# TensorE products that nobody reads, in the leads of two attentions, behind the early far scores and in the last stage of a two-layer transformer

## The edit

Matmuls whose results are not read are added on TensorE: three behind each item of the full attention's lead and one behind each item of the relative attention's lead (into `pO`, which the first values overwrite later), one behind each early far score (into `pG`), and, in the end stage, two behind each of the first 15 rectifications (into `pS[0]`, once its features are taken). The outputs are unchanged.

```diff
@@ full_attention_stage, TensorE
+            def keep_busy(times):
+                for i in range(times):
+                    nc.tensor.matmul(pO[:, :], first["QS"][0][0:SROWS, 0, 0:P], first["KS"][0][0:SROWS, 0, 0:BLK], start=True, stop=True)
+
             for n, item in enumerate(lead):
                 do_item(item)
+                keep_busy(3)
                 if n == last_of(0) + 2:
                     turn_max(0)
@@ middle_stage, TensorE
                 far_products(nc, spare[i % len(spare)], first["QS"][0], first["KS"][0], t, h, ch).then_inc(early_ready, 1)
+                nc.tensor.matmul(pG[:, :], first["QS"][0][0:SROWS, h, 0:P], first["KS"][0][0:SROWS, h, 0:BLK], start=True, stop=True)
@@ end_stage, TensorE
             features(2)
             features(3)
+            pe.wait_ge(s_taken, G)
+            for j in range(FI - 1):
+                pe.wait_ge(relu_done, j + 1)
+                for i in range(2):
+                    nc.tensor.matmul(pS[0][:, 0:GT * P], ident[:, :], aT[0][:, 0, :], start=True, stop=True)
             for n in range(SLOTS):
                 outputs(n)
```

## The computation

```python
x = layernorm(x + attn0(x))      # full softmax attention with rotary positions
x = layernorm(x + ffn0(x))       # tree of 255 sigmoid gates, 256 leaves
x = layernorm(x + attn1(x))      # causal attention with relative keys and values
x = layernorm(x + ffn1(x))

def ffn1(x):                     # 64 features, 16 hidden units each
    s = einsum('btd,dm->btm', x, Win) + bin_
    h = relu(s[..., None] * W1 + b1)
    g = einsum('btmh,mh->btm', h, W2) + b2
    return einsum('btm,md->btd', g, Wout) + bout
```

## Where the time went without the edit

| | |
|---|---|
| time, median of 3 runs | 1149.48 us (1145.24 to 1151.12) |
| profiled execution, its time | 1148.54 us |
| its span, slowest core | 1146.7 us (all cores: 1133.7 to 1146.7) |
| TensorE busy | 1057.1 us, 92% of the span |
| VectorE busy | 897.8 us, 78% |
| ScalarE busy | 806.7 us, 70% |
| GpSimd busy | 152.8 us, 13% |
| granted TensorE clock, mean of the cores | 0.953 to 0.963 |

### Profiler output for the unedited kernel

How to read it: one execution, slowest core, us unless ns; L and a number is a source line. 1 busy time by engine, 2 the same in 40 slices (tenths; PEclk the granted TensorE clock), 3 DMA queues, 4 the chain that set the end, 5 groups by cost and what they waited for, 6 DMA issues and landing times. The chain is left out here.

```text
span 1146.7 us, 17849 instructions; the slowest of 8 cores (1133.7 to 1146.7 us)
## 1 busy us (share of the span) xinstructions
PE 1057.1 (92%) x6474; PEld 392.7 (34%) x6474; DVE 897.8 (78%) x1327; ACT 806.7 (70%) x1551; POOL 152.8 (13%) x356
## 2 busy tenths in 40 slices
PE   7967999999999999999999999998898879999882
PEld 3421222222222222222222222233677525565442
DVE  5878889889889889889889889833688887777215
ACT  3423788888888888888888888886354238788764
POOL 4002400000000000000000000160387410000001
PEclk9996999999999999999999999999999859999995
DMA  7654300002000002000000000000105889998400
GB/s 220 157 130 116 107 15 15 1 15 64 7 15 15 1 15 65 6 15 15 1 15 15 1 1 1 1 2 22 55 18 136 249 225 250 289 270 260 113 32 19
DMA packets 75318, 85.12 MB, mean 74 GB/s; under 512 B 8439, under 2 KB 71383, under 8 KB 74456
## 3 DMA queue, kind: packets, MB, share of 16 engines
q1 hardware_dynamic: 74654, 83.42, 26.8%
q10 hardware_dynamic: 320, 0.53, 0.1%
q0 software_dynamic: 256, 0.03, 0.0%
HBM read 51.92 MB, written 31.72 MB: 73 GB/s over the span
## 5 line engine op out<-in xcount | busy, mean ns | idle before, releaser
L808 ACT ACTIVATE b_PT<-b_pST 128x512 f32<-128x512 f32 x1024 | 555.4, 598 | 124.6 <-PE b_pST L697 96.7
L824 DVE TENSOR_REDUCE b_MX<-b_pS 128x2 f32<-128x1024 f32 x256 | 302.1, 1220 | 38.4 <-PE b_pS L496 38.4
L824 DVE TENSOR_REDUCE MX_first<-b_pS 128x2 f32<-128x1024 f32 x232 | 273.7, 1220 | 41.2 <-PE b_pS L496 41.2
L707 PE MATMUL b_pO<-b_PT,VR 128*32 128x512 f32 x2048 | 273.4, 606 | 0.2 <-ACT b_OT L779 0.2
L697 PE MATMUL b_pST<-QS_first,KS_first 98*128 98x512 bf16 (+1 forms) x768 | 234.3, 387 | 0.0
L697 PEld LDWEIGHTS b_pST<-QS_first,KS_first 98*128 98x128 bf16 (+1 forms) x768 | 59.2, 97 | 236.3 <-ACT b_PT L808 170.4
L496 PE MATMUL b_pS<-KS_first,QS_first 64*128 64x512 bf16 x720 | 117.2, 395 | 15.2 <-PEq L88 7.2
L641 POOL CAST b_NHI<-b_NEG 128x16 bf16<-128x16 f32 x16 | 3.2, 198 | 593.3 <-DVE b_NEG L833 593.3
L697 PE MATMUL b_pST<-b_QS,KS_first 98*128 98x512 bf16 (+1 forms) x256 | 78.5, 384 | 0.2
L707 PEld LDWEIGHTS b_pO<-b_PT,VR 128*32 128x32 f32 x2048 | 40.7, 108 | 107.5 <-issue 106.3
L1280 ACT ACTIVATE f_PT<-f_pST 128x256 f32<-128x256 f32 (+1 forms) x112 | 52.6, 478 | 31.9 <-PE f_pST L1225 31.6
(11 more groups left out here) (249 smaller groups left out, 1219.5 us busy)
## 6 DMA issues: line engine op xcount, KB each, us to landing
f_REL<-PS SPq DMA_DIRECT2D x16, 512.0 KB, 9.0
QKS<-a_PARTS SPq DMA_DIRECT2D x16, 384.0 KB, 4.4
BD_first<-RS SPq DMA_DIRECT2D x8, 768.0 KB, 6.5
RS<-f_RB SPq DMA_DIRECT2D x12, 512.0 KB, 9.5
f_BD<-RS SPq DMA_DIRECT2D x8, 768.0 KB, 7.0
PS<-BD_first SPq DMA_DIRECT2D x16, 320.0 KB, 8.6
PS<-f_BD SPq DMA_DIRECT2D x16, 320.0 KB, 6.2
QS_first<-QKS SPq DMA_DIRECT2D x72, 64.0 KB, 2.0
```

The costliest lines, as they stand in the source:

```text
L707: ins = nc.tensor.matmul(pO[DP * h:DP * (h + 1), :], value_weights(VR, j, u // UNITS * QUAD + h), PT[s % PTS][:, h, :], start=(j == 0), st ...
L808: nc.scalar.activation(PT[s % PTS][:, h, :], pST[n % ST_BANKS][:, :], ACT.Exp).then_inc(st_taken, 1)
L824: nc.vector.tensor_reduce(max_part(MX[u % 2], t, p, chunk), pS[n % S_TILES][:, :, :], AX_X, ALU.max).then_inc(item_taken, 1)
```

## On the chip

The edit cost 1.4% of the run time.

The time is 1163.99 us (median of 5 runs, 1162.24 to 1189.46) against 1149.48 us, a difference of 14.5 us between the medians. The ratio is 1.0143, 95% interval 1.0101 to 1.0185, so the kernel became slower; it is taken over those executions in which neither die lagged the other at a lower clock. The profiled execution took 1167.64 us.

What follows compares the result with a forecast made beforehand. TensorE was taken to limit only just behind the two leads, VectorE to pace the leads. First lead and following steps about 0, early far scores and second lead -1, last stage +4.7: +3.7 us, 1153 us, range 1146 to 1160 us.

Steps and rivals of the forecast that it cites:

- The limits: First lead: VectorE sets the pace, 1.14 us per far score; three products make it about 1.7 us at half clock.
- The step that failed: First lead: clock rises after some 4 us of full work, so 1.5 us lost; last products delay first step 0.6 us.
- The range: Whole kernel: 1146 to 1160 us; chances 0.07 faster by over 0.5%, 0.63 within, 0.30 slower.
- Steps of the full attention behind the first lead: Steps behind the first lead, now at full clock, give back about 1.8 us.
- Early far scores and second lead: Between the first steps and second lead's end: 2 us gained at most, 1.5 us lost if clock falls; counted -1 us.
- End stage: Last stage: 30 products end near 1142.5 us, outputs start 5.7 us later but run some 1 us faster: +4.7 us net.
- the way to a clear loss: Last stage: clock stays at half through its products, ending near 1153 us; time about 1164 us; no separate chance given.

## Looking back

### Why the prediction was wrong

The main cause of the loss is the first lead, the end stage's products are the second. The lead is the 16 items ahead of the full attention's first score step: TensorE makes two score products for an item, VectorE reduces them to row maxima. Where the clock is at 0.50 in it, the three bf16 products per item make TensorE the limit, and the clock stays at 0.50 until the lead is over: 31.0 us instead of 18.2 on the slowest core of the trace, +12.8 us. With an idle stretch put ahead of the lead so that the clock had fallen on every core, the lead took 31.0 us on all eight with these products and 18.2 us on all eight without any. The end stage adds 5.3 us net on that core. The whole change cost 14.5 us, ratio 1.0143.

- The limits were read rightly: VectorE sets the lead's pace, with 1.14 us for an item, and three products lengthen TensorE's work for one beyond that at half clock. The forecast put it at about 1.7 us; it is 1.94 us.
- The step that failed: the forecast let the clock rise after some 4 us of full work, and so charged the lead with 1.5 us. It took that from the steps behind the lead, where TensorE was also busy without a break and the clock did come back. In the lead with the bf16 products TensorE was busy for 31.0 of 31.0 us on the slowest core, at 0.50 all the time; it came to 1.00 some 3 us into the steps that followed. Even at the forecast's own 1.7 us an item, 16 items at 0.50 would have lost 9 us. With f32 products of about the same length in the same place, behind the same idle stretch, the clock was back after 4 to 7 us on all eight cores and the lead took 20.9 to 22.2 us. So which products ran decided whether the clock came back, and not how busy TensorE was by its records.
- The Trainium skill, "TensorE: Matmul & The Clock Gate", section "What's actually happening", says that "the default state is throttled, and activity releases the throttle". The f32 products and the steps behind the lead agree with that. Read as TensorE being busy, it would have brought the clock back in the lead with the bf16 products as well, for a lead of some 21 to 22 us as with the f32 ones; that lead was 31.0 us busy at 0.50, and the measurement decides.
- The range was also too narrow on that side because the lead's cost depends on the state at its start, and that differs from core to core. In the trace of the change four cores kept 1.00 and paid 0.4 us at most (18.4 us), four were at 0.50 and paid 11 to 13 us. The metric takes the slowest, so one such core is enough.
- Where a core came in at 1.00, the same bf16 products mostly held the clock there: through the whole lead on twelve cores (four of the change, four each in two kernels with the same products in the lead), while it fell on two. Without products all six cores of the kernel before that came in at 1.00 fell 2.3 to 3.9 us into the lead. So in this lead these products could keep a full clock and did not restore it; the forecast counted on the second.
- Steps of the full attention behind the first lead: 1.8 us given back were forecast, 1.0 us came on the slowest core (691.7 to 690.7 us).
- Early far scores and second lead: 1 us gained was forecast. The second lead, that of the relative attention, took 1.2 us more on the slowest core (19.4 to 20.6 us), and from its end to the first output copy of the relative attention the median over the cores went from 47.1 to 46.7 us, 0.4 us given back. The clock was raised in that lead, from 0.50 to a mean of 0.84 to 0.91, and bought nothing: VectorE was busy for 18.3 of its 19.4 us already before (read on one core). The sign of this term was wrong on the slowest core, the size small.
- End stage: 4.7 us net were forecast (products that end 5.7 us too late, outputs 1 us faster); measured were 6.3 us less 0.9, net 5.3 us on the slowest core. Here the clock came back 4.8 us after the products began, about as assumed (4.5), and the 30 products took 15.56 us. The forecast's own numbers give more than it wrote: 4.5 us at half clock and the rest of 13.5 us of work at full end near 1143.1 us and not 1142.5, 6.2 us too late, which is what came. Scaled from the six products in 2.86 us, the work would be 14.3 us and not 13.5; on three cores at 1.00 it took 13.2 us. With only these products taken out of the change, the stretch from the first rectification to the first output was 9.95 to 9.96 us again on every core.
- The forecast named 1164 us as the way to a clear loss, with the clock at half through the end stage's products. The time came so by chance, from the other place: the end stage's clock rose, and the first lead's did not.
- How the loss divides: in the trace of the change the four cores at 0.50 in the lead took 13.0 us longer than the four at 1.00 from the lead's first score to the first rectification of the end stage, and the end stage cost all eight cores 3.9 to 6.3 us, less 0.9 in the outputs. Two kernels point the same way but do not settle the shares. With f32 products in the place of the bf16 ones in the first lead, and the rest of the change kept, the ratio was 1.006 (1.0024 to 1.0096); with the end stage's products taken out it was 1.0056 (1.0016 to 1.0097). Both ran on a chip whose slowest cores were at a granted clock of 0.81, where the change itself was not run. How many cores are at 0.50 in their lead differs from trace to trace (four of eight here, none in the traces of two other kernels with the same products in the lead), so the shares in the median stay open.

What it is in the f32 products that brings the clock back was not separated: they differ from the bf16 ones in type, in rows (128 against 96) and in operands. The type alone is not it, since behind the lead the bf16 scores of 98 rows, with pairs of 64-row scores between them, brought the clock back before any f32 values ran. Whether it is the rows was not tested.

### What to carry to other kernels

Size products that only keep TensorE busy by its half clock: with one of them per item the lead stayed at 18.4 to 18.5 us although the clock fell to 0.50 on all eight cores, with three it took 31 us at 0.50. Whether they raise the clock has to be seen in the trace for the very products that are used, on cores that enter the stretch at 0.50, since cores that enter at 1.00 hide the cost: there the same products held the clock. And a higher clock is worth nothing where another engine sets the pace: the mean clock rose on every core here, and the kernel became 1.4% slower.

### What the runs showed of the hardware

TensorE, busy without a gap with bf16 products of 96 rows and 512 columns between pairs of 64-row scores, stayed at a granted clock of 0.50 until the lead was over on twelve cores (for 31.0 us on eight behind a forced idle stretch, for 27.7 to 31.0 us on four in the change itself), while f32 products with the identity, about as long, came to 1.00 within 7 us on all eight cores behind the same stretch. The clock then rose 1.4 to 3.9 us into the bf16 score steps that followed the lead, ahead of any f32 values. On twelve cores that came in at 1.00 the same 96-row products held it there for the 18.4 us of the lead. That a stretch that is full at 0.50 can stay there was not expected.
